# Row maxima from 64-row products, head and weight preparation moved into the second self attention, and units reordered, in a two-layer decoder kernel

## The edit

- A piece of maxima takes heads h and h+2 instead of h and h+1, and each head's product uses only the high part of the query, on 64 rows: one head on partitions 0 to 63, the other, from `q_odd`, on partitions 64 to 127. Before, both were 128-row products with the query's high and low part.
- All 16 heads are prepared in the second self attention; the opening prepares none.
- The gate and up weights are loaded as soon as the first feed-forward block is done, ahead of the heads whose weights haven't been asked for by then, and split into two halves of float16 by GpSimd (three operations for a piece) in the second self attention, where ScalarE and VectorE did it between chunks.
- The query's high part is copied into `q_hm` by a DMA instead of VectorE.
- In a unit, the six pieces of maxima lie one at each step (the first already at the last step of the unit before), the last step's value products stand ahead of the row of maxima, and the other uses move to the step's end.

```diff
-        PREP_EARLY = 3 * (HX - 2)
+        PREP_EARLY = 3 * HX
...
-        MAX_AT = (0, 1, 3, 4, MAXIMA, MAXIMA, MAXIMA)
...
+            if p == PAIRS - 1:
+                items = pairs + ([("row", U + 1, 0)] if U + 1 < NU else []) + maxima_of(U + 2, 0, 1)
+                items += [("out", j - 1, 0)] if u == 0 and j > 0 else []
+                items += chunks[:1] + [("context", U, 0)] + chunks[1:] + extra
+            elif p % 2 == 0:
+                items = chunks[:1] + maxima_of(U + 1, p + 1, p + 2) + chunks[1:] + extra
                 items += [("query", U + 2, 0)] if p == PAIRS - 2 and U + 2 < NU else []
             else:
+                sums = [("sums", U - 1, 0)] if p == 3 and U >= 1 else []
+                items = chunks[:1] + sums + extra + chunks[1:] + maxima_of(U + 1, p + 1, p + 2) + pairs
...
-        SPLIT_AT = [u * PAIRS + p for u in range(UNITS) for p in (PAIRS - 2, PAIRS - 1)]
+        SPLIT_AT = {(("a1", n, "turn"), SLOTS - 1): n for n in range(SPLITS)}
...
-            items = ends[:1] + [("turn", 0, 0)] + late + prep[:1] + [("query", 0, 0)] + ends[1:] + prep[1:2]
-            for k in range(MAXIMA):
-                items += maxima_of(0, k, k + 1) + prep[2 + k:3 + k]
-            return items + [("row", 0, 0), ("query", 1, 0)] + [("chunk", 0, 0), ("chunk", 1, 0)]
+            items = ends[:1] + late[:1] + [("turn", 0, 0)] + late[1:] + [("query", 0, 0)]
+            items += maxima_of(0, 0, 2) + [("query", 1, 0)] + maxima_of(0, 2, MAXIMA)
+            return items + [("row", 0, 0)] + maxima_of(1, 0, 1) + ends[1:] + [("chunk", 0, 0), ("chunk", 1, 0)]
...
-            for h in range(2, HX):
+
+            order = list(front_order())
+            ffn_done = order.index(("out_f0", SLOTS - 1))
+            early = 2 + sum(order.index(at) < ffn_done and n % 3 == 2 for at, n in PREPARE.items())
+            for h in range(2, early):
                 load_head(h)
-
             for j in (HALF - 1, SLOTS - 1):
                 need(sp, "out_f0", j)
             for dst, src in late_loads:
                 sp.dma_start(dst, src).then_inc(sem("late_weights"), 16)
...
+            for h in range(early, HX):
+                load_head(h)
...
+                if what == "query":
+
+                    sp.wait_ge(sem("q_high"), i + 1)
+                    sp.dma_start(q_hm[i % 2][0:LAT, :], q_hl[i % 2][0:LAT, :]).then_inc(sem(f"q_again{i % 2}"), 16)
...
-                        for s in range(2):
-                            h = 2 * heads + s
-                            last = mm(out[0:T, s, 0:hi - lo], q_hl[i % 2][:, h * T:(h + 1) * T], keyT_hi[j][:, lo:hi])
+                        for s, q in enumerate((q_hl[i % 2][0:LAT, :], q_odd[i % 2][LAT:P, :])):
+                            last = mm(out[0:T, s, 0:hi - lo], q[:, heads * T:(heads + 1) * T],
+                                      keyT_hi[j][s * LAT:(s + 1) * LAT, lo:hi])
...
-            pe.wait_ge(sem("head_stored"), HX - 2)
+            pe.wait_ge(sem("head_stored"), HX)
             walk(ITEMS)
...
-                        V.tensor_copy(q_hm[i % 2][0:LAT, :], q_hl[i % 2][0:LAT, :]).then_inc(sem("q_again"), 1)
...
-                        V.tensor_reduce(pmax[:, 2 * heads:2 * heads + 2, piece:piece + 1],
+                        V.tensor_reduce(pmax[:, heads:heads + 3:2, piece:piece + 1],
...
+            def split_weights(n):
+
+                need(pool, "kT1_sb", SLOTS - 1)
+                pool.wait_ge(sem("late_weights"), 16 * len(late_loads))
+                high, low, w = split_piece(n)
+                G.tensor_scalar(w, w, WSCALE, 1.0, ALU.mult, ALU.mult).then_inc(sem("w_scaled"), 1)
+                pool.wait_ge(sem("w_scaled"), n + 1)
+                G.tensor_copy(high, w).then_inc(sem("w_high"), 1)
+                pool.wait_ge(sem("w_high"), n + 1)
+                G.tensor_tensor(low, w, high, ALU.subtract).then_inc(sem("w_split"), 1)
```

More of the change, by code:

```diff
@@ L432, in decoder_kernel, with extras @@
         MAXIMA = UH // 2 * NPIECE
-        MAX_AT = (0, 1, 3, 4, MAXIMA, MAXIMA, MAXIMA)
         def maxima_of(U, lo, hi):
-            return [("max", U, k) for k in range(lo, hi)]
+            return [("max", U, k) for k in range(lo, hi)] if U < NU else []
         KEYS_AT = (0, 2, 4)
         FFN = [("gate", 0), ("up", 0), ("gate", 1), ("up", 1)]
-        def between(U, p):
-            uses = []
+        def extras(U, p):
             j, u = divmod(U, UNITS)
-            if U + 1 < NU:
-                uses += [maxima_of(U + 1, k, k + 1) for k in range(MAX_AT[p], MAX_AT[p + 1])]
+            extra = []
+            if p == 0 and u == UNITS - 2 and j + 1 < SLOTS:
+                extra.append(("turn", j + 1, 0))
             if u == 1 and j > 0 and p == 1:
-                uses.append([("flip", j - 1, 0)])
+                extra.append(("flip", j - 1, 0))
             if u == 1 and 0 < j < SLOTS - 1 and 1 < p <= 1 + len(FFN):
-                uses.append([(FFN[p - 2][0], j - 1, FFN[p - 2][1])])
+                extra.append((FFN[p - 2][0], j - 1, FFN[p - 2][1]))
             if u == 2 and 0 < j < SLOTS - 1 and p == 1:
-                uses.append([("down", j - 1, 0)])
+                extra.append(("down", j - 1, 0))
             if u == UNITS - 2 and p in KEYS_AT and j < SLOTS - 1:
[L455 to L458, removed]
+                extra.append(("keys", j + 1, KEYS_AT.index(p)))
+            return extra
         def unit_items(g):
@@ L464, in unit_items @@
             j, u = divmod(U, UNITS)
-            uses = between(U, p)
+            extra = extras(U, p)
             chunks = [("chunk", n, 0) for n in (2 * g + 2, 2 * g + 3) if n < NU * NCH]
             late = [("out_begin", j, 0)] if g == NPAIR - 1 else []
-            if g in SPLIT_AT:
-                late.append(("split", SPLIT_AT.index(g), 0))
             if g in ROTATE_STEPS:
                 late.append(("rotate", 0, HALF * 4 + ROTATE_STEPS.index(g)))
-            everything = [use for group in uses for use in group]
             pairs = [("pair", g - 1, 0), ("pair", g, 0)] if p % 2 else []
[L474 to L479, removed]
+            if p == PAIRS - 1:
[4 more added lines that the diff above has]
+                items = chunks[:1] + maxima_of(U + 1, p + 1, p + 2) + chunks[1:] + extra
                 items += [("query", U + 2, 0)] if p == PAIRS - 2 and U + 2 < NU else []
-                items += late
             else:
[L483 to L486, removed]
+                sums = [("sums", U - 1, 0)] if p == 3 and U >= 1 else []
+                items = chunks[:1] + sums + extra + chunks[1:] + maxima_of(U + 1, p + 1, p + 2) + pairs
+            items += late
             if j > 0 and (u, p) in NORM_AT and (j < SLOTS - 1 or NORM_AT[u, p].startswith("ln5")):
@@ L506, in opening @@
             ends = [("front_end", j, 0) for j in range(SLOTS)]
-            prep = [("prep", n, 0) for n in range(PREP_EARLY, 3 * HX)]
-            items = ends[:1] + [("turn", 0, 0)] + late + prep[:1] + [("query", 0, 0)] + ends[1:] + prep[1:2]
-            for k in range(MAXIMA):
-                items += maxima_of(0, k, k + 1) + prep[2 + k:3 + k]
-            return items + [("row", 0, 0), ("query", 1, 0)] + [("chunk", 0, 0), ("chunk", 1, 0)]
+            items = ends[:1] + late[:1] + [("turn", 0, 0)] + late[1:] + [("query", 0, 0)]
+            items += maxima_of(0, 0, 2) + [("query", 1, 0)] + maxima_of(0, 2, MAXIMA)
+            return items + [("row", 0, 0)] + maxima_of(1, 0, 1) + ends[1:] + [("chunk", 0, 0), ("chunk", 1, 0)]
         def tail():
@@ L539, in released @@
                 eng.wait_ge(sem("dve_read"), dve_count[item])
-        switch = ITEMS.index(("front_end", SLOTS - 1, 0))
-        prepared = ITEMS.index(("prep", 3 * HX - 1, 0))
+        switch = max(at for at, item in enumerate(ITEMS) if item[0] == "front")
         HEAD_BANK = 3
@@ L553, in decoder_kernel @@
             if item in numbers and item not in bank_of or item[0] == "out_begin":
-                free = [b for b in WORK if b != held and (at > switch or b not in LATE_BANKS) and (at > prepared or b != HEAD_BANK)]
+                free = [b for b in WORK if b != held and (at > switch or b not in LATE_BANKS)]
                 banks = [(b, b + 1) for b in free if b + 1 in free] if item[0] == "max" else [(b,) for b in free]
@@ L610, in _, with repeat_keys @@
                 sp.dma_start(dst, src).then_inc(sem("late_weights"), 16)
[L612 to L617, removed]
+            for h in range(early, HX):
+                load_head(h)
+            def repeat_keys(j, k):
+                sp.wait_ge(sem("key_again"), j * NPIECE + k + 1)
+                lo, hi = chunk_at(k * CPIECE), chunk_at((k + 1) * CPIECE)
+                sp.dma_start(keyT_hi[j][LAT:P, lo:hi], keyT_hi[j][0:LAT, lo:hi]).then_inc(sem("key_twice"), 16)
             sp.wait_ge(sem("key_ones"), 1)
@@ L622, in _ @@
                 sp.dma_start(keyT_lo[j][LAT:LAT + 1, :], keyT_lo[0][LAT:LAT + 1, :]).then_inc(sem("ones_again"), 16)
```

(20 more changed lines are left out.)

## The program it belongs to

```python
x = layernorm(x + L0_attn(x))          # cumulative linear attention
x = layernorm(x + L0_xattn(x, ctx))    # 16 heads, causal
x = layernorm(x + L0_ffn(x))
x = layernorm(x + L1_attn(x))          # 32 heads, 8 key groups, quantised weights, rotary
x = layernorm(x + L1_xattn(x, ctx))    # below
x = layernorm(x + L1_ffn(x))           # silu(x @ gate.T) * (x @ up.T) @ down.T

# L1_xattn: x (100, 256) per batch, ctx (1444, 64) per batch, 16 heads, latent width 64
q_big = einsum((x @ Wq.T) per head, w_kc_q)
q_r   = einsum(q_big, W_qr)                       # queries
k_r   = einsum(rope(ctx), W_kr)                   # keys of every head
attn  = softmax(q_r @ k_r.T)                      # 100 x 1444 per head
out   = (attn @ rope(ctx)) @ w_kc_kv.T per head, then @ Wo.T
```

## The kernel as it stood

| | |
|---|---|
| median of 3 runs (lowest to highest) | 530.1 us (529.75 to 530.3) |
| profiled execution, span of the slowest core | 530.3 us |
| spans of the eight cores | 527.1 to 530.3 us |
| busy TensorE products, its weight loads | 478.7 us (90%), 342.0 us (64%) |
| busy VectorE, ScalarE, GpSimd | 345.7, 230.8, 272.7 us |
| TensorE, GpSimd busy from 160 to 220 us | 56.5 us, 14.2 us of 60 |
| granted TensorE clock (1.00 is full) from 220 to 240 us, from 280 to 320 us, elsewhere before 520 us | 0.83, 0.91, 1.00 |
| TensorE waiting for row maxima, 260 to 500 us | 4.8 us, 4 times |
| query copy on VectorE, 16 of them | 486 ns median |
| weight split on ScalarE and VectorE, 8 pieces | 0.62 and 0.67 to 1.88 us each, from 259.0 to 311.5 us |
| gate, up and down weights, 1 MB each | issued at 222.7 us |

### One profiled run, no edit

How to read it: one execution, slowest core, us unless ns; L and a number is a source line. 1 busy time by engine, 2 the same in 40 slices (tenths; PEclk the granted TensorE clock), 3 DMA queues, 4 the chain that set the end, 5 groups by cost and what they waited for, 6 DMA issues and landing times.

```text
span 530.3 us, 10602 instructions; the slowest of 8 cores (527.1 to 530.3 us)
## 1 busy us (share of the span) xinstructions
PE 478.7 (90%) x4078; PEld 342.0 (64%) x4078; DVE 345.7 (65%) x655; ACT 230.8 (44%) x638; POOL 272.7 (51%) x268
## 2 busy tenths in 40 slices
PE   3989899897999999887898889998999989999995
PEld 3956568785777676655565546776667766665574
DVE  1486857477557777856677877748867488677142
ACT  1723443123445565313653544446534465364411
POOL 9055511114393420111886886637866368777701
PEclk9999999999999999979998989999999999999998
DMA  7950000002112222370000000000000000000000
GB/s 208 290 156 1 2 1 1 0 4 68 36 37 70 70 71 55 93 232 1 2 1 11 5 2 1 1 6 19 0 1 1 6 19 1 2 2 0 2 1 17
DMA packets 13756, 19.86 MB, mean 37 GB/s; under 512 B 2523, under 2 KB 9976, under 8 KB 13578
## 3 DMA queue, kind: packets, MB, share of 16 engines
q1 hardware_dynamic: 13706, 19.18, 12.8%
HBM read 18.20 MB, written 0.41 MB: 35 GB/s over the span
## 4 chain that ended last, share of the span: by engine, by line
PE 63%; DVE 11%; ACT 10%; POOL 8%; issue 5%; DMA 1%; SPq 0%; POOLq 0%; ACTq 0%; DVEq 0%
PE psum L635 60%; POOL scores L1642 6%; ACT prob_ring L1025 3%; ACT probsT L1025 2%; PE psum L733 2%; ACT parts L1025 2%; DVE pmax L1491 1%; DMA a_bo<-in_L_attn_bo 1%; DVE xf_tok L1251 1%; PE psum L675 1%; DVE stat L1243 1%; ACT out_w L1025 1%; ACT q_hl L1025 1%; PE psum L847 1%; PE psum L823 0%
## 5 line engine op out<-in xcount | busy, mean ns | idle before, releaser
L1025 ACT ACTIVATE prob_ring<-psum 120x400 f32<-120x400 f32 (+2 forms) x224 | 100.7, 466 | 158.3 <-PE psum L635 156.6
L1642 POOL TENSOR_TENSOR scores<-scores,prob_ring 120x800 f32<-120x800 f32 x63 | 119.4, 1895 | 28.6 <-ACT prob_ring L1025 23.2
L1491 DVE TENSOR_REDUCE pmax<-psum 100x2 f32<-100x960 f32 (+1 forms) x96 | 108.0, 1157 | 25.6 <-PE psum L635 25.5
L635 PE MATMUL psum<-prob_ring,ctx_tok 120*64 120x200 f32 (+1 forms) x768 | 77.9, 346 | 0.0
L635 PE MATMUL psum<-q_hl,hid 128*120 128x400 f16 (+1 forms) x192 | 68.0, 354 | 7.0 <-ACT q_hm L1025 2.9
L635 PEld LDWEIGHTS psum<-prob_ring,ctx_tok 120*64 120x64 f32 (+1 forms) x768 | 52.0, 140 | 22.2 <-issue 8.0
L635 PE MATMUL psum<-hid,q_hl 128*100 128x480 f16 (+1 forms) x192 | 56.3, 375 | 10.0 <-DVE pmax L1491 4.8
L635 PEld LDWEIGHTS psum<-q_hl,hid 128*120 128x120 f16 (+1 forms) x192 | 25.3, 132 | 40.4 <-ACT prob_ring L1025 20.3
L635 PE MATMUL psum<-q_hm,kblock 65*121 65x400 f16 (+1 forms) x144 | 48.1, 334 | 0.0
L1642 POOL TENSOR_TENSOR scores<-prob_ring 121x800 f32<-121x800 f32 x16 | 31.1, 1942 | 30.3 <-ACT prob_ring L1025 30.0
L1565 POOL TENSOR_TENSOR kblock<-expq,rows_sb 128x400 f16<-128x400 f16 x32 | 26.5, 853 | 32.7 <-PE psum L635 24.4
(11 more groups left out here) (190 smaller groups left out, 884.6 us busy)
## 6 DMA issues: line engine op xcount, KB each, us to landing
prob_ring<-in_head_w SPq DMA_DIRECT2D x16, 288.0 KB, 3.1
f_W<-in_L_ffn_W SPq DMA_DIRECT2D x2, 1024.0 KB, 11.7
prob_ring<-in_head_w SPq DMA_DIRECT2D x16, 96.0 KB, 3.2
ctx_tok<-in_ctx SPq DMA_DIRECT2D x4, 360.0 KB
a_weights<-in_a_weights SPq DMA_DIRECT2D x1, 1024.0 KB
prob_ring<-in_head_w SPq DMA_DIRECT2D x16, 64.0 KB, 3.3
f_W<-in_L_ffn_w_gate SPq DMA_DIRECT2D x1, 1024.0 KB, 7.9
a_weights<-in_L_ffn_w_up SPq DMA_DIRECT2D x1, 1024.0 KB, 10.7
```

Of the source, the lines that this page charges most:

```text
L635: return nc.tensor.matmul(out, lhsT, rhs, start=start, stop=stop)
L1025: return nc.scalar.activation(out, in_, func, **kw)
L1491: V.tensor_reduce(pmax[:, 2 * heads:2 * heads + 2, piece:piece + 1], w[0:T, :, 0:chunk_at((piece + 1) * CPIECE) - chunk_at(piece * CPIECE) ...
L1642: G.tensor_tensor(psums[0:K, :, :], old[0:K, :, :], prob[g % 4][0:K, :, :], ALU.add)\
```

## Expected

The prediction took TensorE to set the time in the loop over the second cross attention's sixteen units. Its terms, 19 - 5 + 3 + 5.5 - 4.6, gave about 18 us saved, so 512 us, range 502 to 524.

## Timing with the edit

The edit cost 3.5% of the run time.

The changed kernel takes 550.3 us (median of 4 runs, 548.3 to 551.8) against 530.2 us: a ratio of 1.0349 (95% interval 1.0318 to 1.0379), 20 us slower where 18 us faster had been forecast. In the profiled execution the cores span 541.2 to 548.5 us, and none is spared.

A forecast was written before the change was run, and what follows sets the result against it.

The forecast's parts named there:

- 0.2 us less for each of 96 pairs, 19 us: Second cross attention's row maxima: each pair's two products run side by side at half the time, saving 19 us.
- I take 5 us off: Loop over the units: TensorE waits more often for ScalarE's exponentials feeding two score banks, giving back 5 us.
- The splits and query copies, 3 us: VectorE loses 16 query copies and eight weight splits, behind which TensorE stood for maxima: 3 us saved.
- The opening, 5.5 us saved: Opening: maxima without head preparations between them save 3 to 4 us, normalisations moved behind 2 more; counted as 5.5.
- two heads more in the first half, 4.6 us lost: Already full first half: two more heads, about 2.3 us of TensorE each, cost 4.6 us.
- The prediction's rival: Early gate/up loads and GpSimd's splits stall TensorE 15 to 20 us, half products save nothing: 540 us; slower, chance 0.06.

## Afterwards

### Why the prediction was wrong

**The main cause is the new order of the units.** The prediction took the reordering as free and gave it no term. With only the former order put back, everything else of the change kept, the kernel runs at 0.9976 of the time before (0.9953 to 0.9998), where the full change runs at 1.0349: 19 to 20 us. Ten later units on one core take 163.5 us before, 178.7 with the change, 163.3 with the former order. Part of that core's 15 us is clock: on the two cores of the changed kernel whose granted clock is 1.00 from 320 to 500 us these units take 174.2 us, so the order costs about 1.1 us a unit there; the other six, with 0.91 from 360 to 380 us and on some cores less than 1.00 later, take up to 178.7. The second step that failed is the saving of 19 us in the maxima, where the runs show about 2 us lost; it is told further down.

The order costs because VectorE takes the items in the list's order. Before, it reduced all six pieces of a unit's maxima and only then took the reciprocal of the sums (1.41 us) and multiplied with it (about 0.4 us), so the maxima were ready 1.5 us ahead of the row that carries them to the scores (the kernel before, one core):

```profile
387.05 0.17 DVE L1496 TENSOR_REDUCE umax<-pmax 100x4 f16<-100x12 f32 x1
387.43 1.41 DVE L1501 RECIPROCAL drec<-psum 128x200 f32<-128x200 f32 x1 [0.22 <-PE psum L635]
...
388.68 0.34 PE L635 MATMUL psum<-ident_m,umax 100*1 100x100 f16 x4
```

In the new order the sums and two of the pieces have changed places. In the changed kernel the maxima are ready only when the value products of the last step have begun (VectorE's and TensorE's timelines on one core):

```profile
391.05 1.41 DVE L1480 RECIPROCAL drec<-psum 128x200 f32<-128x200 f32 x1
392.50 0.40 DVE L1485 TENSOR_TENSOR reluq<-reluq,drec 128x200 f32<-128x200 f32 x1
392.82 1.15 DVE L1470 TENSOR_REDUCE pmax<-psum 100x2 f32<-100x960 f32 x1
...
394.19 1.16 DVE L1470 TENSOR_REDUCE pmax<-psum 100x2 f32<-100x960 f32 x1 [0.22 <-PE psum L632]
...
395.09 1.57 PE L632 MATMUL psum<-prob_ring,ctx_tok 120*64 120x200 f32 x16
...
395.38 0.17 DVE L1475 TENSOR_REDUCE umax<-pmax 100x4 f16<-100x12 f32 x1
```

The new order hides this wait by putting the value products (1.5 us) ahead of the row, but they are then missing behind it, where they had covered ScalarE's copy of the row and the first exponentials:

```profile
382.28 0.34 PE L632 MATMUL psum<-ident_m,umax 100*1 100x100 f16 x4
382.90 0.37 PE L632 MATMUL psum<-hid,q_hl 64*100 64x484 f16 x1 [0.28 <-DVE q_hl L1462]
...
383.40 0.35 PE L632 MATMUL psum<-q_hl,hid 128*121 128x400 f16 x1
383.59 0.33 PE L632 MATMUL psum<-q_hm,kblock 65*121 65x400 f16 x1
383.77 0.33 PE L632 MATMUL psum<-q_hl,hid 128*121 128x400 f16 x1
383.94 0.33 PE L632 MATMUL psum<-q_hm,kblock 65*121 65x400 f16 x1
384.52 0.38 PE L632 MATMUL psum<-q_hl,hid 128*121 128x400 f16 x1 [0.25 <-DVE pmax L1470]
```

From the row to the maxima is 0.62 us, from the second chunk to the third 0.58 where neighbouring products otherwise start 0.17 apart (the third chunk writes the score bank of the first, so it needs the first exponential; VectorE's name on this wait is that of the semaphore that came last, and with 128-row maxima the profile puts the same gap down to ScalarE's exponential). Moving the row back ahead of the value products, alone or with the first maxima, brings the wait back instead: 0.53 us ahead of the row, units of 14.4 and 14.1 us for 14.3, 1.0348 for the second. Putting all maxima and the row back but leaving the sums ahead of the last pieces gives 546.8 and 547.8 us, with 14.3 us of waiting for the unit's maxima on one core; leaving the former order but moving two pieces, the second a step earlier and the last behind the sums, gives 1.0588 (1.0554 to 1.0621), with 1.4 us of that waiting in one unit and parts of the loop at a lower granted clock. So the places of maxima, sums, row and value products belong together. In a unit without other pieces, from one row to the next is 14.32 us in the changed kernel (382.28 to 396.60 us on one core) and 13.32 with the former order (371.38 to 384.70). By the starts in these two timelines some 0.3 us of that lies at the row, 0.4 ahead of the third chunk and 0.2 around the sums; no run took these gaps one by one. Why the clock fell isn't shown either: all eight cores of the changed kernel stand 1.65 us for maxima between 360 and 373 us, and two of them keep 1.00 there.

**"0.2 us less for each of 96 pairs, 19 us" failed.** The two 64-row products do run side by side, 0.01 us apart at most in the rows read, but the stretch from the product ahead of a pair to the chunk behind it went from 0.58 to 0.60 us: ahead of the pair 0.17 became 0.27, behind its start 0.41 became 0.33 where the step needed 0.2. The step that failed took the time between starts as the products' columns alone. 128-row weights are loaded while another 128-row product runs; in the traces the load of a 64-row pair, and that of the first 128-row product after it, begins only with its own product. What the overlap saves, these two starts take back. The 64-row products alone, in the kernel before, gave 1.0042 (1.0023 to 1.0061), and the change without them 546.7 us instead of 550.3. The Trainium skill, "TensorE: Matmul & The Clock Gate", section "The mechanism", says that products on different row groups of the array overlap; the trace agrees for the pair itself. The same section says that a weight load is pulled ahead of running products when its row group doesn't conflict with theirs or when it goes to the background weight buffer. The trace agrees in part: 128-row loads, which share all rows with the 128-row product that runs, overlap it, as in the kernel before (load from 380.13 us beside two products from 379.90, its own product from 380.31), while the loads between a 64-row pair and its neighbours, a 65-row product ahead and a 128-row one behind, stand still, with 0.30 and 0.21 us of idle ahead of them. Shared rows alone don't tell the two kinds apart; why these loads stand still isn't shown.

**"I take 5 us off" for exponentials** named a real wait but put it down to shorter products; the pairs' stretch isn't shorter, and the waits come from chunks that the new order leaves without anything between.

**The splits and query copies, 3 us, were under-sized.** With the former order kept, the four units in which ScalarE and VectorE had split the weights went from 66.1 to 56.3 us, 9.8 us; the full change kept 5.9 of them. Some of it is clock: from 280 to 300 us the granted clock on that core is 1.00 with the former order and was 0.91 before. The query copies show no part in it: the ten units without splits take 163.3 us for 163.5.

**The opening, 5.5 us saved, and two heads more in the first half, 4.6 us lost, came out as a sum, in part by luck.** On one core, from the first values of the second self attention to the first chunk, the time went from 94.0 us (150.94 to 244.91) to 92.9 (158.99 to 251.92). But the first maxima still take 9.1 us up to the row (9.7 before) where 3 to 4 us were to go; the gain is in the stages ahead of them. What the two heads cost was not measured alone.

**The loads were seen, but only in the slower case.** The prediction's rival had the head weights behind 3 MB, with the heads' and GpSimd's stalls at 15 to 20 us. The mechanism is there, at a smaller size: the early load alone costs 2.4 us by the medians, 3.4 by the ratio (1.0065, 1.0035 to 1.0095); in the full change the key transposes of the second self attention begin 8.1 us later on one core (133.7 to 141.8 us), 5.1 us of it TensorE waiting for a head's weights, and the granted clock of 120 to 140 us is 0.83 where it was 1.00. GpSimd's splits show no such stall: on that core TensorE waits for GpSimd nowhere from 100 to 250 us, and the second self attention starts 8.1 us late, the first chunk 7.0. The rival's other half, products that save nothing, came true. Its sum, 540 us, lies 10 us under the time measured, and most of the loss came from the order, which it didn't have.

### What to carry to other kernels

An order of work that every engine walks is a schedule for each of them: before moving an item, follow it through the queue of the engine that consumes it, and see what longer work now stands ahead of it there. A small reduction late in a unit, behind a reciprocal, can cost more than the arithmetic that a change takes away. And price a narrower product by the starts of its neighbours, weight loads among them, and not by its columns.

### What was not expected of the hardware

A pair of 64-row products between a 65-row and a 128-row one took 0.60 us from the start of the product ahead to the start of the one behind, where two 128-row products of the same width, twice the rows, took 0.58. With 96 such pairs the page's idle time ahead of the weight loads of the pairs' first products is 34.7 us, 21.8 of it with no wait that the profile shows.

The granted clock of the loop from 320 to 500 us, 1.00 on all eight cores before, was lower in parts on six cores of the changed kernel, on one (0.83 from 360 to 380 us) with the former order put back, and on one (0.95 to 0.97 from 420 to 460 us) with 128-row maxima in the new order.
